# An expert loop with its down product one step sooner, and another split of the output normalisation

## What was changed

In the loop, all three engines take `down` and the copy of its result for pair p - 1 instead of p - 2 in step p; `turn_act` and `act_turned` for pair p stand at the end of step p instead of in step p + 1; the loop has one step less. The output groups are 3, 2, 2, 1 tiles instead of 3, 3, 2. ScalarE adds the attention's shift to `x_tok` ahead of them and only centres each tile (`total - mean`); one VectorE operation then multiplies by the root and adds the residual, for all tiles. Before, ScalarE scaled and shifted, and VectorE or (for the second group) GpSimd added the residual. The cast of the token numbers moves from VectorE to GpSimd.

```diff
-    OUT_GROUPS = [slice(0, GROUP), slice(GROUP, NJ - 2), slice(NJ - 2, NJ)]
-    POOL_GROUP = 1
+    OUT_GROUPS = [slice(0, 3), slice(3, 5), slice(5, 7), slice(7, NJ)]
-        STEPS_AFTER = range(PAIRS - 2, PAIRS + 2)
+        STEPS_AFTER = range(PAIRS - 2, PAIRS + 1)
@@ tensor, step
-                if FIRST + 2 <= p < PAIRS:
-                    down(p - 2, i)
                 if FIRST < p < PAIRS + 1:
-                    turn_act(p - 1, i)
-                if PAIRS <= p:
-                    down(p - 2, i)
+                    down(p - 1, i)
                 if p + 2 < PAIRS or not isinstance(i, int):
                     turn(p + 2, i)
+                if FIRST <= p < PAIRS:
+                    turn_act(p, i)
@@ scalar, step
                 if FIRST < p < PAIRS + 1:
-                    act_turned(p - 1, i)
+                    y_odd(p - 1, i)
                 if p + 2 < PAIRS or not isinstance(i, int):
                     hi(p + 2, i)
-                if FIRST + 2 <= p < PAIRS + 2:
-                    y_odd(p - 2, i)
+                if FIRST <= p < PAIRS:
+                    act_turned(p, i)
@@ scalar, output
+            for j in range(NJ):
+                act.activation(x_tok[:, j], x_tok[:, j], ACT.Identity, bias=ln_t[:, N_ATT, 6, j:j + 1]).then_inc(x1_whole, 1)
             for o in range(len(OUT_GROUPS)):
                 i, a = norm_order[OUT_NORM - 1 + o]
                 roots(OUT_NORM + o)
                 act.wait_ge(shift_ready, 2 + o)
-                for j in range(a.start, min(a.stop, NJ - 1)):
-                    act.activation(total[:, j], total[:, j], ACT.Identity, bias=ln_t[:, i, 6, j:j + 1],
-                                   scale=ln_t[:, i, 5, j:j + 1]).then_inc(out_normed, 1)
+                for j in range(a.start, a.stop):
+                    act.activation(total[:, j], total[:, j], ACT.Identity, bias=ln_t[:, i, 6, j:j + 1]).then_inc(out_centred, 1)
@@ vector, token numbers (the cast is now GpSimd's, ahead of its gathers)
-            chain(v.tensor_reduce(token_f, tokens.rearrange("p (h m) -> p m h", h=2), AX_X, ALU.add))
-            v.tensor_copy(token_of[:], token_f).then_inc(token_ready, 1)
+            v.tensor_reduce(token_f, tokens.rearrange("p (h m) -> p m h", h=2), AX_X, ALU.add).then_inc(token_ready, 1)
@@ vector, step
                 if FIRST <= p < PAIRS:
                     gated(p, i)
+                if FIRST < p < PAIRS + 1:
+                    y_even(p - 1, i)
                 if p + 2 < PAIRS or not isinstance(i, int):
                     lo(p + 2, i)
-                if FIRST + 2 <= p < PAIRS + 2:
-                    y_even(p - 2, i)
@@ vector, output
+            def outputs(o):
+
+                i, a = norm_order[OUT_NORM - 1 + o]
+                v.wait_ge(x1_whole, a.stop)
+                for j in range(a.start, a.stop):
+                    v.wait_ge(out_centred, j + 1)
+                    v.scalar_tensor_tensor(result[:, j], total[:, j], ln_t[:, i, 5, j:j + 1], x_tok[:, j], ALU.mult, ALU.add
+                                           ).then_inc(o_ready[o], 1)
+
             for o, a in enumerate(OUT_GROUPS):
                 for j in range(a.start, a.stop):
                     combine(j)
-                    if j == OUT_GROUPS[1].start:
-                        add_x1(v, 0)
-                    if j == OUT_GROUPS[-1].start:
-                        refine(OUT_NORM + o - 1, True)
                 chain(sum_statistics(a.stop - 1))
                 finish_statistics(OUT_NORM + o, 1.0, LN_EPS)
-                if o != len(OUT_GROUPS) - 2:
-                    refine(OUT_NORM + o, True)
-
-            i, j = N_OUT, NJ - 1
-            v.wait_ge(shift_ready, 1 + len(OUT_GROUPS))
-            v.tensor_scalar(total[:, j], total[:, j], ln_t[:, i, 5, j:j + 1], ln_t[:, i, 6, j:j + 1],
-                            ALU.mult, ALU.add).then_inc(last_normed, 1)
-            add_x1(v, len(OUT_GROUPS) - 1)
+                v.tensor_scalar(ln_t[:, N_OUT, 6, a], mv[:, N_OUT, a, 0], -1.0, None, ALU.mult).then_inc(shift_ready, 1)
+                if o:
+                    outputs(o - 1)
+                refine(OUT_NORM + o)
+            outputs(len(OUT_GROUPS) - 1)
@@ gpsimd, behind its gathers
-            add_x1(g, POOL_GROUP)
```

More of the change, by code:

```diff
@@ L49, in block_kernel @@
     WARM_START, WARM_UP, WARM_RANKS, WARM_GATHER, WARM_GATHERED = 13, 9, 5, 4, 5
-    GROUP = (NJ - 2) // 2
-    OUT_GROUPS = [slice(0, GROUP), slice(GROUP, NJ - 2), slice(NJ - 2, NJ)]
-    POOL_GROUP = 1
+    OUT_GROUPS = [slice(0, 3), slice(3, 5), slice(5, 7), slice(7, NJ)]
     ROUND = 1.5 * 2.0 ** 23
@@ L179, in block_kernel @@
         var_ready, root_ln, root_ready = (sem(n) for n in ("var_ready", "root_ln", "root_ready"))
-        shift_ready, out_normed = sem("shift_ready"), sem("out_normed")
+        shift_ready, out_centred = sem("shift_ready"), sem("out_centred")
         first_added = sem("first_added")
-        total_ready, last_normed = sem("total_ready"), sem("last_normed")
+        total_ready, x1_whole = sem("total_ready"), sem("x1_whole")
         hat_ready = sem("hat_ready")
@@ L202, in block_kernel @@
             sem(n) for n in ("tile_hot_ready", "pos_hot_ready", "tile_lo_ready", "tile_hi_ready", "token_psum", "token_ready"))
+        token_cast = sem("token_cast")
         xt_in = [sem(f"xt_in{u}") for u in range(RING)]
@@ L275, in block_kernel @@
         ATT_NORM, FFN_NORM, OUT_NORM = B + 1, B + 2, B + 3
[L277 to L284, removed]
         block = ctx.enter_context(nc.Block())
@@ L839, in finish_statistics, with refine @@
                 v.tensor_scalar(ln_t[:, i, 0, a], mv[:, i, a, 1], scale, eps, ALU.mult, ALU.add).then_inc(var_ready, 1)
-            def refine(n, want_shift=False):
+            def refine(n):
                 i, a = norm_order[n - 1]
@@ L847, in refine @@
                 chain(v.scalar_tensor_tensor(ln_t[:, i, 5, a], ln_t[:, i, 4, a], 1.5, ln_t[:, i, 2, a], ALU.add, ALU.mult))
-                if want_shift:
-                    chain(v.scalar_tensor_tensor(ln_t[:, i, 6, a], mv[:, i, a, 0], -1.0, ln_t[:, i, 5, a], ALU.mult, ALU.mult))
-                    v.tensor_tensor(ln_t[:, i, 6, a], ln_t[:, i, 6, a], ln_t[:, N_ATT, 6, a], ALU.add).then_inc(shift_ready, 1)
             def normalise(n, src, dst, ready, pairs=range(NJ // 2)):
@@ L1185, in _ @@
                             ALU.mult).then_inc(tile_hi_ready, 1)
+            g.wait_ge(token_ready, 1)
+            g.tensor_copy(token_of[:], token_f).then_inc(token_cast, 1)
             g.wait_ge(normed_out, 16 * B)
-            g.wait_ge(token_ready, 1)
+            g.wait_ge(token_cast, 1)
             for p in range(FIRST, PAIRS):
```

## The computation

```python
x = x + _layernorm(attention(_layernorm(x)))    # additive attention: cumulative sums along the sequence
x = x + _layernorm(ffn(_layernorm(x)))

# ffn: 16 experts of inner width 128, top 2 of 16 for each token, and one shared expert
g = einsum('th,ehi->tei', xt, Wg); u = einsum('th,ehi->tei', xt, Wu)
y = einsum('tei,eih->teh', silu(g) * u, Wd)
routed = einsum('tke,tk,teh->th', one_hot(topk_idx), w, y)
shared = silu(xt @ sWg) * (xt @ sWu) @ sWd
```

## The kernel as it stood

| | us |
|---|---|
| time, median of 3 runs (lowest to highest) | 158.47 (157.64 to 160.04) |
| time of the profiled execution | 158.58 |
| its span | 156.8 |
| PE busy | 125.3 (80%) |
| DVE busy | 98.4 (63%) |
| POOL busy | 85.4 (54%) |
| ACT busy | 78.7 (50%) |

### Profiler output for the unedited kernel

The page is one execution under the profiler, slowest core; times in us unless marked ns, Lnnn a source line. Parts: engine busy times, 40 slices in busy tenths (PEclk is TensorE's granted clock), DMA queues, the critical chain, the costliest instruction groups (busy, mean ns, idle before and its releaser), DMA issues.

```text
span 156.8 us, 2432 instructions
## 1 busy us (share of the span) xinstructions
PE 125.3 (80%) x671; PEld 89.2 (57%) x672; DVE 98.4 (63%) x260; ACT 78.7 (50%) x165; POOL 85.4 (54%) x101
## 2 busy tenths in 40 slices
PE   4899999999998999899897999999998986000000
PEld 1385544443448995546466999999997875000000
DVE  0875596699999885796723354355353432676782
ACT  3163774959390676578332554654553556040151
POOL 7403486799978000023777777777700147777560
PEclk9999999999999975999999999999999999755555
DMA  4994517137999200412244456658898548536304
GB/s 147 305 385 175 175 34 206 57 87 231 271 375 385 91 6 0 134 53 81 75 107 121 95 165 185 214 136 158 99 131 161 176 141 271 146 112 187 115 0 167
DMA packets 17306, 24.15 MB, mean 154 GB/s; under 512 B 1680, under 2 KB 13072, under 8 KB 17296
## 3 DMA queue, kind: packets, MB, share of 16 engines
q1 hardware_dynamic: 14992, 17.73, 34.2%
q0 software_dynamic: 2304, 6.29, 19.5%
HBM read 15.63 MB, written 8.39 MB: 153 GB/s over the span
## 4 chain that ended last, share of the span: by engine, by line
PE 31%; POOL 25%; DVE 18%; DMA 12%; issue 10%; ACT 2%; DVEq 0%; ACTq 0%; POOLq 0%
POOL s_feat L1194 18%; PE bank L360 11%; DMA s_feat<-normed,token_of 6%; PE bank L455 4%; POOL h_feat L1207 4%; DVE p_feat L912 3%; POOL m_feat L1207 3%; DMA m_feat<-y_slots,slot_of 3%; PE bank L547 2%; PE bank L369 2%; PE bank L379 2%; DMA x_tok<-x 2%; DVE s_feat L911 2%; DVE e_feat L919 2%; DVE s_feat L881 1%
## 5 line engine op out<-in xcount | busy, mean ns | idle before, releaser
L1194 POOL DMA_INDIRECT s_feat<-normed,token_of x32 | 30.7, 961 | 12.1 <-issue 9.4
L945 DVE TENSOR_TENSOR xl<-bank,xh 128x512 fp32r<-128x512 f32 x16 | 11.1, 691 | 22.5 <-ACT xh L720 22.5
L360 PE MATMUL bank<-h_feat,w_attn 128*128 128x512 f32 x48 | 21.3, 592 | 0.0
L499 PE MATMUL bank<-w_hi,xh 128*128 x62 | 17.5, 304 | 0.0
L520 PE MATMUL bank<-w_down,act_rows 128*128 x62 | 16.3, 387 | 0.6 <-ACT act_rows L735 0.5
L499 PE MATMUL bank<-w_lo,xh 128*128 x62 | 16.2, 282 | 0.0
L360 PEld LDWEIGHTS bank<-h_feat,w_attn 128*128 128x128 f32 x48 | 9.0, 190 | 11.0 <-issue 10.5
L1153 POOL TENSOR_TENSOR w_lo<-w_stage,w_hi 128x512 fp32r<-128x512 f32 x8 | 10.0, 1267 | 8.4 <-DVE rows L855 7.9
L400 PE MATMUL bank<-ones_bf 128*128 128x512 bf16 x36 | 11.9, 489 | 2.9 <-POOL earlier L1130 2.1
L499 PE MATMUL bank<-w_hi,xl 128*128 x62 | 12.4, 281 | 0.0
L720 ACT ACTIVATE xh<-bank 128x512 fp32r<-128x512 f32 x16 | 9.6, 599 | 5.2 <-PE bank L485 4.7
(11 more groups left out here) (171 smaller groups left out, 283.0 us busy)
## 6 DMA issues: line engine op xcount, KB each, us to landing
y_slots<-p_feat SPq DMA_DIRECT2D x16, 256.0 KB, 2.9
w_down<-expert_w SPq DMA_DIRECT2D x1, 2176.0 KB, 12.2
w_stage<-expert_w SPq DMA_DIRECT2D x8, 256.0 KB, 3.6
rows<-expert_w SPq DMA_DIRECT2D x8, 256.0 KB, 3.1
y_slots<-zeros SPq DMA_DIRECT2D x1, 2048.0 KB, 16.8
x_tok<-x SPq DMA_DIRECT2D x4, 256.0 KB, 3.8
w_attn<-attn_w SPq DMA_DIRECT2D x2, 512.0 KB, 6.8
normed<-rows SPq DMA_DIRECT2D x2, 512.0 KB, 2.9
```

What stands on the lines that cost most here:

```text
L360: last = pe.matmul(att_bank(pair, oc)[:], w[:, ic, oc * P:(oc + 1) * P], src[:, ic, b * S:(b + 1) * S], start=ic == 0, stop=ic == C - 1)
L499: last = pe.matmul(dst, a[:, u, t, c, :], w[:, bass.ds(experts[t], 1), c * GU:(c + 1) * GU], start=n == 0, stop=n == len(parts) - 1)
L945: v.tensor_tensor(xl[:, u].rearrange("p t c s -> p (t c s)"), bank[2 + par][:], xh[:, u].rearrange("p t c s -> p (t c s)").bitcast(F32), A ...
L1194: g.indirect_dma_start(out=x_tiles[:, p % RING, t], out_offset=None, in_=normed, in_offset=bass.IndirectOffsetOnAxis(token_of[:, m:m + 1], ...
```

## Forecast, written ahead of the run

The prediction took the kernel's end as a chain: expert loop paced by full TensorE, store of pair 11, GpSimd's gathers, VectorE's combine, output. Sum: 158.5 - 3.3 + 0.0 = 155.2 us, range 153.4 to 157.4.

## Measured

Run time went up by 0.61%.

| | before | after |
|---|---|---|
| median of 20 runs (lowest to highest), us | 158.55 (157.1 to 161.63) | 159.3 (157.5 to 161.34) |
| ratio of the times, 95% interval | | 1.0061 (1.0032 to 1.009) |
| time of the profiled execution, us | 158.58 | 158.52 |
| its span, us | 156.8 | 156.4 |

The change made the kernel slower by 0.6%, where 155.2 us and a gain of 2% were forecast. The two profiled executions lie the other way round by 0.4 us of span, so the 0.6% itself is not to be found in them. What they do show is why the 3.3 us that were expected did not come.

A forecast was written before the change was run, and what follows sets the result against it.

The forecast's parts named there:

- the 3.3 us that were expected: End of the loop: store of pair 11 lands near 123.8, so the gathers of chosen rows start 3.3 us sooner.
- In the loop TensorE is full; new and old order hold the same work per step, so its pace should stay.: Expert loop: TensorE sets the pace, and the reordering leaves the time per step unchanged.
- The store of pair 11 sets when the output part starts, and gains 4.3 us.: Loop end: last store the gathers wait for; its copy should end near 120.6 instead of 124.87, 4.3 us sooner.
- Of this, 1 us was to be lost to full transfers, with 3.2 us from copy to landing.: Store of pair 11: joins a transfer backlog of some 3.5 us at 120, landing near 123.8; 3.3 us kept.
- The output part comes out even behind the gathers.: Combine and normalise on VectorE: end moves by -0.3 to +0.7 us relative to the gathers, taken as 0.
- The cast on GpSimd, 0.2 us either way.: Cast of the token numbers, moved to GpSimd: worth 0.2 us either way.

## Afterwards

### Why the prediction failed

The main cause of the measured outcome: in the new order TensorE's instruction stream stops in each step until VectorE's product is done, and its register load of the expert numbers (0.54 to 1.1 us), which then still lies ahead of the down product, no longer hides behind the matrix products. The loop's mean step grew from 2.99 to 3.35 us. Eleven such steps are 3.9 us, and the loop began 0.4 us later in the profiled execution: together the 4.3 us that the earlier down product was worth. With the load alone moved ahead of that wait, and all else as in the change, the product of pair 11 came 2.8 of these 3.9 us sooner, and the kernel took 156.42 us, ratio 0.9819 (0.9716 to 0.9922) to the kernel before.

- **"In the loop TensorE is full; new and old order hold the same work per step, so its pace should stay."** This step failed. The work is the same and the engine was full before, but only because its instruction stream ran ahead of it. The step 12 of before shows how little was to spare: the load ended at 117.4 and the down product began at 117.87, no later behind it than behind a stall (0.35 to 0.45 us). A wait that ends late (VectorE's product at 120.54, the transpose behind it at 120.72) took the lead away: the stream went on at 120.59, and TensorE stood 0.26 to 0.65 us ahead of every second down product of the later steps. With the loop's order alone, the rest as before, the same stalls came and the ratio was 1.0008 (0.9946 to 1.007).
- **Every second step.** A late down product gives VectorE time to be done with the next activation, so the next wait is over early: 0.9 us to spare for pair 10 (product ended at 116.86, transpose at 117.75), 0.2 us for pair 11. That is read from the trace and was not tried. Each of the five stalls goes with a load of 0.60 to 1.11 us, and steps whose load takes 0.54 us have none. Longer loads fall on alternate steps in the old order too and cause no stall there. Its one stall, 0.18 us ahead of the down product of pair 11, stands behind another wait that held the stream: for the rows of pair 14, from 118.1 to 119.7, with a load of 0.53 us. What makes some loads longer was not tried. Nor was the loop's branch (0.24 us in the stream, at 113.37), which lies in the longest step, 4.17 us; the pattern does not hang on it, since with the loop's order alone the stalls stand ahead of the down products of pairs 4, 6, 8, 10 and 12 instead of 5, 7, 9, 11 and 13.
- **The store of pair 11 sets when the output part starts, and gains 4.3 us.** That this store is the one waited for was right: it was seen at 127.05, the gathers began at 127.50. Its gain was right in sign but needed the old pace: with the load moved, the product came 2.8 us sooner than after (46.2 against 49.0 us behind the first token gather), at 3.07 us a step and not the 2.99 of before. The other 1.1 of the 3.9 us did not come back.
- **Of this, 1 us was to be lost to full transfers, with 3.2 us from copy to landing.** Oversized as far as was seen: with the load moved the store took 2.50 us, against 2.1 before. It was issued 1 us later in the loop than the one forecast, so the moment that was forecast was not met.
- **The output part comes out even behind the gathers.** Right. From the first gather of chosen rows to the end of the last VectorE operation it is 26.7 us before and after, although VectorE now writes all eight tiles, of which it wrote five before. Behind it, the last transfer is of one tile instead of two and takes 1.7 us. Alone, with the cast, it gave a ratio of 0.9963 (0.9909 to 1.0016) to the kernel before.
- **The cast on GpSimd, 0.2 us either way.** Too small to see: from VectorE's sum of the token numbers to the first gather it was 1.30 us before and 1.36 after.

What stays open is the measured 0.6% itself: the profiled executions of before and after show the output part starting within 0.04 us of each other, and a repeat of the kernel after gave 1.002 (0.9956 to 1.0083), so that its cause was not found. Why the new order, once the load is moved, still takes 3.07 us a step and not 2.99 was not tried either.

### What to carry to other kernels

A full engine is full for its instruction stream too. Before a software pipeline is reordered, look for what the busy rows do not count (register loads, address arithmetic, branches), and ask whether it stands behind a wait that now ends late; moving one such instruction ahead of the wait was worth 2.8 us up to the last product here. A row "issue" on the engine that sets the pace, with an instruction of its queue ending just before, was the sign here.

### What the runs showed of the hardware

A load of two expert numbers into TensorE's registers took 0.54 us in most steps and 0.6 to 1.1 us in others; a load of one number took 0.31 us (median, up to 0.70). In all 16 steps of the kernel after, the instruction stream went on 0.05 to 0.06 us after the end of the VectorE product that the transpose waits for: the wait held not only the transpose but all that stood behind it. Down products that followed a stall started 0.35 to 0.45 us behind the end of the load, with register operations for their addresses in between. Where the loop's waits left the stream its lead, 31 loads of one number in place of 16 came with 0.4 us more up to pair 11, about what two equal executions differ by; where they did not, with 1.7 to 2.0 us.
